# Reordering the front of a fused attention and expert kernel: idle products out, one projection between the value products, table loads at chosen places

## The diff under test

The 24 and the 10 products without use on TensorE are gone. The value products of a block are made chunk by chunk, the first chunk ahead of the next block's turning and the second behind it, each waiting only for its own copied chunk. The first projection (job 0: block 0, first 128 query columns) stands among the products of the second block instead of behind the fourth, and is made in bank half 6 instead of 0; job 3, which uses half 6 too, now waits for the copy of job 0, and job 4 waits for none. ScalarE copies the first chunk of a block ahead of the next block's normalising and the second behind it. Three ScalarE operations with a result that nobody reads (Sqrt, Silu, Exp) stand where their tables are to be loaded. The last slot's down product stands behind the first scores of the attention.

```diff
--- before.py
+++ after.py
@@ -206,7 +206,7 @@
         tr_ps = [half_bank(0), half_bank(1)]
         vr_ps = [half_bank(2 + k) for k in range(4)]
 
-        pj_ps = {job: half_bank(i) for job, i in {(0, 0): 0, (0, 1): 1, (0, 2): 3, (2, 2): 6, (2, 0): 0, (2, 1): 1,
+        pj_ps = {job: half_bank(i) for job, i in {(0, 0): 6, (0, 1): 1, (0, 2): 3, (2, 2): 6, (2, 0): 0, (2, 1): 1,
                                                   (1, 0): 4, (1, 1): 5, (3, 0): 6, (3, 1): 1}.items()}
         inverse_ps = half_bank(2)[:, 0:2 * SW]
         rank_ps = half_bank(2)[:, 0:2 * NT * E]
@@ -666,28 +666,37 @@
             act.dma_start(cos_s[:, :], cos_t).then_inc(small_loaded, 16)
             act.dma_start(sin_s[:, :], sin_t).then_inc(small_loaded, 16)
 
-            def copy_columns(k):
-                for c in range(C):
-                    act.wait_ge(tr_ready, C * k + c + 1)
-                    act.activation(xn_t[k][:, c, :], tr_ps[c], ACT.Copy).then_inc(xn_t_ready, 1)
+            def copy_columns(k, c):
+                act.wait_ge(tr_ready, C * k + c + 1)
+                act.activation(xn_t[k][:, c, :], tr_ps[c], ACT.Copy).then_inc(xn_t_ready, 1)
+
+            def store_normed(k):
                 act.wait_ge(xn_ready, 2 * (k + 1))
                 act.dma_start(xn_d[k * TB * P:(k + 1) * TB * P, :].rearrange("(t p) d -> p t d", p=P),
                               xn[:, k * TB:(k + 1) * TB, :]).then_inc(xn_stored, 16)
 
             act.wait_ge(pool_made, 7)
+
+            act.activation(std[1][:, 0:1], eps[:, 0:1], ACT.Sqrt)
             for k in range(2 * B):
                 act.wait_ge(stats_ready, k + 1)
                 act.activation(std[k % 2][:, :], mean_var[k % 2][:, :, 1], ACT.Sqrt, bias=eps[:, 0:1]).then_inc(std_ready, 1)
+                if k:
+                    copy_columns(k - 1, 0)
                 act.wait_ge(shift_ready, k + 1)
                 for j in range(TB // 2, TB):
                     last = act.activation(xn[:, k * TB + j, :], xs[:, k * TB + j, :], ACT.Identity,
                                           bias=neg_shift[k % 2][:, j:j + 1], scale=rstd[k % 2][:, j:j + 1])
                 last.then_inc(xn_ready, 1)
                 if k:
-                    copy_columns(k - 1)
-            copy_columns(2 * B - 1)
+                    copy_columns(k - 1, 1)
+                    store_normed(k - 1)
+            for c in range(C):
+                copy_columns(2 * B - 1, c)
+            store_normed(2 * B - 1)
             act.wait_ge(diff_ready, 1)
             act.activation(gate_t[:, 1, :], gate_t[:, 0, :], ACT.Exp).then_inc(gate_exp, 1)
+            act.activation(std[1][:, 0:1], eps[:, 0:1], ACT.Silu)
             def copy_projected(k, m):
 
                 act.wait_ge(pj_ready, made(k, 2))
@@ -760,6 +769,8 @@
                 expert(t, t % 2, last=t == SLOTS - 1, beside=shared_with(t))
                 if t == 1:
                     high_part(0)
+                if t == SLOTS - 1:
+                    act.activation(std[1][:, 0:1], eps[:, 0:1], ACT.Exp)
                 if t == 2:
                     for k, m in COPIES[10:12]:
                         copy_projected(k, m)
@@ -1142,9 +1153,6 @@
             mm = nc.tensor.matmul
             pe.wait_ge(pool_made, 5)
 
-            for _ in range(24):
-                mm(idle_ps, ident[:, :], ident[:, :], start=True, stop=True)
-
             def columns(k):
 
                 pe.wait_ge(xn_ready, 2 * (k + 1))
@@ -1157,23 +1165,19 @@
                     last.then_inc(tr_ready, 1)
 
             columns(0)
-            for _ in range(10):
-                mm(idle_ps, ident[:, :], ident[:, :], start=True, stop=True)
             pe.wait_ge(small_loaded, 16 * 6)
             pe.wait_ge(pool_made, 8)
-            for k in range(2 * B):
-                if k < 2 * B - 1:
-                    columns(k + 1)
-                pe.wait_ge(xn_t_ready, C * (k + 1))
+            def values_logits(k, c):
+                pe.wait_ge(xn_t_ready, C * k + c + 1)
                 for j in range(TB):
-                    for c in range(C):
-                        last = mm(vr_ps[k][:, j * P:(j + 1) * P], xn_t[k][:, c, j * P:(j + 1) * P], wvr[:, c, :],
-                                  start=(c == 0), stop=(c == C - 1))
-                last.then_inc(vr_ready, 1)
+                    last = mm(vr_ps[k][:, j * P:(j + 1) * P], xn_t[k][:, c, j * P:(j + 1) * P], wvr[:, c, :],
+                              start=(c == 0 and j == 0), stop=(c == C - 1), skip_group_check=True)
+                if c == C - 1:
+                    last.then_inc(vr_ready, 1)
 
             def project_block(k, m, chunks=range(C)):
 
-                freed = {(2, 0): (0, 0), (2, 1): (0, 1), (3, 0): (3, 2), (3, 1): (2, 1)}.get((k, m))
+                freed = {(2, 2): (0, 0), (2, 1): (0, 1), (3, 0): (3, 2), (3, 1): (2, 1)}.get((k, m))
                 if freed is not None and chunks[0] == 0:
                     pe.wait_ge(pj_copied, copied(*freed))
                 for c in chunks:
@@ -1187,7 +1191,16 @@
                 if chunks[-1] == C - 1:
                     last.then_inc(pj_ready, 1)
 
-            project_block(*JOBS[0])
+            for k in range(2 * B):
+                values_logits(k, 0)
+                if k == 1:
+                    project_block(*JOBS[0], [0])
+                if k < 2 * B - 1:
+                    columns(k + 1)
+                values_logits(k, 1)
+                if k == 1:
+                    project_block(*JOBS[0], [1])
+
             project_block(*JOBS[1])
             pe.wait_ge(vr_taken, 4 * B)
             project_block(*JOBS[2], [0])
@@ -1321,8 +1334,6 @@
                     pe.wait_ge(pj_copied, len(COPIES))
                     pe.wait_ge(ka_loaded[0], 128)
                 expert(t, t % 4, 16 * ((t + 1) // 4 + 1), beside=shared_with(t))
-            down(SLOTS - 1, (SLOTS - 1) % 4, last_y_ps)
-
 
             def scores(q, v, p, kt, s, j, banks=None, parts=(0, 1)):
                 if s is not None and parts[0] == 0:
@@ -1376,6 +1387,7 @@
             pe.wait_ge(m_loaded[0], 64)
             pe.wait_ge(mx_taken, taken(2, 0))
             scores(0, 0, 0, 0, None, 0)
+            down(SLOTS - 1, (SLOTS - 1) % 4, last_y_ps)
             pe.wait_ge(y_copied, SLOTS)
             scores(0, 0, 0, 0, None, 1)
 
```

## What the kernel has to compute

```python
xn = _layernorm(x, axis=-1)
# attention: 16 query heads and 4 key/value heads of 16
Q, K, V = xn @ W_q, xn @ W_k, xn @ W_v
scores = einsum('bhqd,bhkd->bhqk', rope(Q), rope(K_rep)) / HEAD_DIM ** 0.5
attn = einsum('bhqk,bhkd->bhqd', softmax(scores), V_rep) @ W_o
# experts: 8, top 2
topk_logits, selected = top_k(xn @ Wr, 2)
router_probs = softmax(topk_logits)
for e in range(8):
    w_e = where(selected == e, router_probs, 0.0).sum(-1)
    h = (clip(silu(xn @ Wg[e]), -7, 7) * (xn @ Wu[e])) @ Wd[e]
    out = out + h * w_e
return x + attn + out
```

## Baseline

| | |
|---|---|
| Median of 3 runs | 503.08 us |
| Profiled execution | 502.7 us, its span 500.8 us |
| PE (TensorE matmul) busy | 489.8 us, 98% |
| ACT (ScalarE) busy | 407.3 us, 81% |
| DVE (VectorE) busy | 371.2 us, 74% |
| POOL (GpSimd) busy | 171.7 us, 34% |
| PE's share of the chain that ended last | 93% |

### Its profile

The page is one execution under the profiler, slowest core; times in us unless marked ns, Lnnn a source line. Parts: engine busy times, 40 slices in busy tenths (PEclk is TensorE's granted clock), DMA queues, the critical chain, the costliest instruction groups (busy, mean ns, idle before and its releaser), DMA issues.

```text
span 500.8 us, 10995 instructions
## 1 busy us (share of the span) xinstructions
PE 489.8 (98%) x3952; PEld 266.5 (53%) x3952; DVE 371.2 (74%) x870; ACT 407.3 (81%) x551; POOL 171.7 (34%) x214
## 2 busy tenths in 40 slices
PE   7999999999999999999999999999999999999997
PEld 7836999888888633433333334333334343334433
DVE  4683867977876578788888887888888888883113
ACT  2646766665665699999999999999999999997682
POOL 5007677544521002241651426523444225400000
PEclk9999999999999999999999999999999999999999
DMA  8992467754573122123133024013223212001101
GB/s 288 370 311 62 114 204 233 210 169 154 132 208 87 65 70 82 43 60 91 45 90 102 24 71 142 24 46 103 69 63 92 81 44 65 23 3 33 43 33 63
DMA packets 41428, 52.76 MB, mean 105 GB/s; under 512 B 9792, under 2 KB 27584, under 8 KB 41376
## 3 DMA queue, kind: packets, MB, share of 16 engines
q1 hardware_dynamic: 29152, 34.36, 22.8%
q0 software_dynamic: 3408, 9.31, 7.0%
q10 hardware_dynamic: 8816, 8.40, 5.0%
HBM read 36.18 MB, written 15.60 MB: 103 GB/s over the span
## 4 chain that ended last, share of the span: by engine, by line
PE 93%; ACT 2%; DMA 2%; DVE 1%; issue 1%; ACTq 1%; DVEq 0%
PE bank L1351 28%; PE bank L1341 15%; PE bank L1281 13%; PE bank L1220 9%; PE bank L1291 7%; PE bank L1237 5%; PE bank L1396 3%; PE bank L1181 3%; PE bank L1273 2%; PE bank L1259 2%; DMA sin_s<-rope_sin 2%; ACT xn_t L730 2%; PE bank L1337 2%; PE bank L1170 1%; PE bank L1185 1%
## 5 line engine op out<-in xcount | busy, mean ns | idle before, releaser
L779 ACT ACTIVATE big<-bank 128x1024 f32<-128x1024 f32 x256 | 247.9, 1025 | 10.2 <-PE bank L1341 10.2
L1351 PE MATMUL bank<-big,v_st 128*32 128x384 f32 (+2 forms) x1696 | 154.3, 436 | 0.0
L1341 PE MATMUL bank<-qs,kb 64*128 64x512 f32 x512 | 133.8, 419 | 0.7 <-ACT big L779 0.7
L991 DVE TENSOR_REDUCE mx<-bank 128x1 f32<-128x512 f32 x128 | 87.8, 686 | 28.8 <-PE bank L1230 21.0
L986 DVE TENSOR_REDUCE mx<-bank 128x1 f32<-128x512 f32 x128 | 87.7, 685 | 15.6 <-PE bank L1222 12.6
L730 ACT ACTIVATE xn_t<-bank 128x512 f32<-128x512 f32 x128 | 76.4, 597 | 21.5 <-PE bank L1259 14.4
L997 DVE CUSTOM_DVE_ANT_0 xn_t<-bank,xn_t 128x512 f32<-128x512 f32 x128 | 87.1, 681 | 0.0
L1341 PEld LDWEIGHTS bank<-qs,kb 64*128 64x128 f32 x512 | 63.9, 184 | 33.9 <-issue 16.7
L1281 PE MATMUL bank<-xn,work 128*128 128x128 f32 x624 | 76.0, 275 | 0.0
L1281 PEld LDWEIGHTS bank<-xn,work 128*128 128x128 f32 x624 | 72.9, 192 | 0.6 <-issue 0.5
L1351 PEld LDWEIGHTS bank<-big,v_st 128*32 128x32 f32 x1696 | 33.3, 108 | 68.8 <-issue 35.6
(11 more groups left out here) (149 smaller groups left out, 533.2 us busy)
## 6 DMA issues: line engine op xcount, KB each, us to landing
qs<-q_hl SPq DMA_DIRECT2D x64, 128.0 KB, 2.8
rows_out<-xn ACTq DMA_DIRECT2D x37, 128.0 KB, 2.7
ka<-k_hl SPq DMA_DIRECT2D x64, 64.0 KB
kb<-k_hl SPq DMA_DIRECT2D x64, 64.0 KB
xs<-in_L_attn_x SPq DMA_DIRECT2D x4, 512.0 KB, 6.3
big<-in_L_ffn_Wg SPq DMA_DIRECT2D x16, 128.0 KB, 6.5
big<-in_L_ffn_Wu SPq DMA_DIRECT2D x16, 128.0 KB, 6.6
big<-in_L_ffn_Wd SPq DMA_DIRECT2D x16, 128.0 KB, 6.5
```

What stands on the lines that cost most here:

```text
L779: act.activation(probs[kt % 2][:, 2 * j:2 * j + 2, :].rearrange("p r q -> p (r q)"), st_ps[j][:, :], ACT.Exp, scale=1.0 / math.sqrt(HD)).t ...
L991: nc.vector.reduce_max(mx[h][:, STEPS + k, 1:2], max_bank(v, i), axis=X_AXIS).then_inc(mx_taken, 1)
L1341: last = mm(out[i], kb[p][half[i], kt // QT, keys], qs[q][half[i], j, :], start=False, stop=True, skip_group_check=kt > 0)
L1351: last = mm(o_ps[32 * r:32 * (r + 1), columns], v_st[p][:, key_block(kt), :], probs[kt % 2][:, r, columns], start=(kt == 0 and columns.sta ...
```

## Expected

The prediction took TensorE to bound the front. Its terms, 1.7 + 1.6 + 0.65 - 0.3 = 3.65 us over 503.08, gave 506.7 us, between 504.8 and 508.0 us, with chance 0.86 of slower.

## Timing with the edit

Run time went up by 1.0%.

The changed kernel takes 507.35 us in the median of 9 runs (506.69 to 510.42), the kernel before 503.07 us (502.96 to 503.16). The ratio, which goes by means, is 1.0103 with a 95% interval of 1.0082 to 1.0124: 5.2 us slower. The scatter is itself a finding. The kernel before stays within 0.2 us. Of twelve executions of the changed one on record, six took 506.7 to 507.35 us with a mean granted clock of 1.0, five took 510.05 to 510.42 us with 0.993, and one lay between (507.93 us, 0.997). The profiled execution is one of the long ones.

The account below looks back on a forecast made before the run.

Parts of the forecast that it names:

- the wait of TensorE for VectorE's choice of experts: Ahead of TensorE's counts: with one projection fewer to cover VectorE's picks, TensorE waits out 1.7 us.
- TensorE bounds the front and waits for the rotation table: Front: TensorE stands until the last rotation table at 13.7 us, then works almost without a gap to the slots.
- The projection ahead of the last values: Fourth block's values: the moved projection comes ahead of them, delaying VectorE's routing; 1.7 us added.
- The wait for the bank: Ahead of job 3: it waits for ScalarE's copy of job 0, begun only when job 2 is ready; 0.65 us idle.
- the forecast's two terms: In the front: the moved projection, 1.7 us, and job 3's wait for the copy of job 0, 0.65 us.
- The start from rest: Behind 13.7 us: without idle products TensorE starts after standing still, which costs about 1.6 us.
- Given back, 0.3 us at the first exponential: First exponential: could start 1.1 us earlier, but the second scores wait behind the last down product; 0.3 us counted.
- that the forecast had put at nothing: Front: earlier normalising from the moved Sqrt table and the split copies have no idle time to fill.

Follow-up runs that it names:

- a second kernel with the filled wait: The changed kernel with six products without use in TensorE's wait for the picks, and jobs 3 and 4 with banks exchanged: 505.93 us, ratio 1.0057.

## Looking back

### Why the prediction fell short: the waits were right, the clock behind one of them was missing

The prediction was 506.7 us, between 504.8 and 508.0, from a sum of 3.65 us. The median of 507.35 us lies inside the range, but the measured mean change is 5.2 us (ratio 1.0103, interval 1.0082 to 1.0124), which is 508.3 us and outside it. The step that failed is the wait of TensorE for VectorE's choice of experts: it was counted at its length, and the fall of TensorE's clock that follows it in about half of the executions was not in the sum. Executions without that fall take 507.0 us on average, which is inside the range.

**The main cause of the slowdown** is that the front of the kernel, in which TensorE had no idle time between 13.8 us and the first slots, lost its idle products (the 24 and the 10 without use) and got one projection moved ahead. The change lets TensorE start its needed work from rest, puts a projection ahead of the logits on which VectorE's expert choice hangs, and so opens waits. Putting back the idle products and the projection, and leaving all else, gives 502.38 us where the kernel before takes 503.33: all of the loss lies in these two edits. In executions without a fall of the clock the moved projection with its waits costs 2.3 us (504.72 against 502.38 us, both with the idle products in). The missing idle products cost 2.3 to 2.6 us (such executions lie 3.6 to 4.0 us above the kernel before without them and 1.4 us with them), and 1.9 us where the projection stands behind the values (504.23 against 502.38 us). What else the change does gives 0.95 us back, which leaves the 3.6 to 4.0 us. In about half of the executions 3 us come on top, the clock fall.

**TensorE bounds the front and waits for the rotation table: right.** The table landed at 13.7 us in both profiles (13.0 to 13.5 us in those of the other runs), and the work behind it grew by what was put in front.

**The projection ahead of the last values costs 1.7 us: right.** From first to last value product it took 11.76 us with the projection among them and 10.03 us without. VectorE's choice then came 1.6 us after TensorE had run out of other work, as foreseen.

**The wait for the bank, 0.65 us: right.** The key projection of the second batch element uses the same bank half as the moved one, and waits until ScalarE has copied that one out. The trace shows 0.7 us of wait in front of the last eight of the twelve instructions of key products, and none once the banks were exchanged; the twelve take 2.97 us in two pieces and 2.73 us in one. Together with the projection that is 2.4 us by the forecast's two terms; by time it is 2.34 us, from 504.72 us (idle products back; the mean of the only two executions without a fall) and 502.38 us (both back).

**The start from rest, 1.6 us: right in kind, too small.** The forecast took it from one execution: 24 idle products, 48 instructions, took 7.33 us from rest, and 5.8 us at the pace of 20 later ones. The same 48 took 7.16 us in one other profile and 8.24 us in another, so the same working gives 1.4 to 2.5 us. In the value products themselves the loss is of that size: they took 14.34 us in the changed kernel against 11.76 us with the idle products back, 2.6 us, and 14.16, 13.12 and 14.45 us in three other profiles that start from rest (the changed kernel again, and the two with the wait filled), so 1.4 to 2.7 us. The clock row does not show it (it reads 1.00 there); the durations do: the first eight value instructions took 2.08 us after rest and 1.16 us behind idle products. The times scatter too: 503.35 to 505.59 us without idle products and with the projection behind the values, 502.00 to 503.15 us with them. The Trainium skill, "TensorE: Matmul & The Clock Gate", Part 1, says that the array starts at 1.2 GHz and is released to 2.4 GHz by activity, and that one and the same kernel shows different numbers of slow products from run to run. These durations and this scatter agree with both.

**What the sum left out: a wait can cost more than its length.** The forecast counted the wait for VectorE's choice as 1.7 us, and it was 1.57 us long. In the profiled execution TensorE started again at 32.4 us, the granted clock fell to 0.50 within half a microsecond and stayed there until past 39 us, and the twelve key-product instructions behind the wait took 5.61 us; in an undisturbed execution of the same kernel they took 2.97 us. Six products without use in that wait, nothing else, removed the fall: five executions of 506.37 to 506.94 us at a clock of 1.0, and none fell in five more of a second kernel with the filled wait. By the means the kernel with the wait filled takes 1.0065 times as long as the kernel before (1.0052 to 1.0078) and the second one 1.0057 times (1.0044 to 1.0070); with the wait open it is 1.0103 times (1.0082 to 1.0124) and, on the chip of the second, 1.0102 (1.0081 to 1.0123). There, with the wait open, three of six executions fell wholly or in part (507.61, 509.39, 509.76 us against 506.3 to 506.6). The other explanation, that the cold start is to blame, fell: with the idle products back and the wait left open four of six fell all the same, and with the cold start but without the wait none of eleven did. The wait for the bank is not the cause either: it was still there when the filled wait had removed the fall, and in the profiled execution the clock fell ahead of it. The same page of the Trainium skill, in its section on HAM oscillation, describes idle gaps of TensorE after which the next products start slow; this case shows a fall behind a gap of 1.57 us, only in part of the executions, and not always at once: with the idle products back the profiled execution ran at full clock for 2.0 us behind the gap before it fell. Why one execution falls and the next does not, no run here shows.

**Given back, 0.3 us at the first exponential: wrong place, too small.** The first exponential did move, from 2.8 to 1.8 us behind the last gate and up products, but the second waits for the scores behind the last down product, so the second one came 3.8 us behind them before and 3.9 us after: nothing. The Silu table loaded early gives 0.28 us in the first slots: from the first gate and up product to the third slot's turning 5.57 us with both edits undone, 5.85 before, where the load stood in the second slot:

```profile
46.55 1.28 ACT L743 ACT_TABLE_LOAD   x1
```

The value products with the turnings between them take 10.03 us with both edits undone and 10.22 before (13.79 to 24.01 us), another 0.2 us that the forecast had put at nothing. In total the rest of the change gives 0.95 us by the medians (ratio 0.9983, interval 0.9974 to 0.9992); where the remainder comes from was not isolated.

That the executions without a fall come so near to 506.7 us is in part luck: the start from rest was taken 0.7 to 1.0 us too small and what is given back 0.65 us too small, and the two errors cancel.

### What to carry to other kernels

When the order of work is changed on the engine that sets the time, follow what hangs on each result: work moved ahead of the product that another engine waits for delays that engine's whole chain, and the wait comes back at the next meeting point, even if no work was added. On TensorE products without use need not be waste if they stand in a wait just ahead of needed work; here six of them in a 1.6 us wait removed a loss of 3 us that came in every second execution. A kernel whose executions fall into two groups is to be looked at in both: the mean granted clock beside each time (0.993 and 1.0 here) told the groups apart before any trace was read.

### What the runs showed of the hardware that was not expected

A wait of TensorE of 1.57 us was followed by a fall from 2.4 to 1.2 GHz in 13 of the 24 executions of kernels with this wait, counting three that fell in part, and in none of the 32 of kernels in which it was absent or filled. In both profiles that caught a fall it lasted 6.8 us; it began 0.4 us behind the wait in the changed kernel (the clock row reads 1.00 from 32.5 to 32.8 us and 0.57 from 32.8 to 33.0) and 2.0 us behind it in the kernel with the idle products back (TensorE started again at 29.45 us; the row reads 1.00 from 31.0 to 31.3 us and 0.75 from 31.3 to 31.6). A shorter wait did no such harm: in the kernel with both edits undone TensorE stood 1.19 us for the rotation table, at a granted clock of 1.00 before and after, the eight instructions behind it took 1.16 us as they did where no wait stood ahead of them, and none of its eleven executions fell. Of the two slow stretches the clock row shows only one: it reads 0.50 behind the wait, but 1.00 from 13.8 us on, where the first eight value instructions took 2.08 us instead of 1.16. A start from rest at half rate has to be read from durations of equal instructions, not from that row.
